# Expert phase: LayerNorm applied by VectorE with one operation a row tile, instead of by ScalarE with scale and bias

**Profiler page.** One profiled execution on the slowest core, in us unless ns is written; L12 is line 12 of the kernel. 1 busy time (PEld: TensorE's weight loads), 2 busy tenths in 40 slices (PEclk: granted clock), 3 DMA queues, 4 the chain that ended last, 5 costly groups with the idle time before them and its releaser, 6 DMA issues. The chain is left out here.

```text
span 1410.1 us, 15224 instructions
## 1 busy us (share of the span) xinstructions
PE 1045.4 (74%) x4327; PEld 788.9 (56%) x4327; DVE 759.8 (54%) x1740; ACT 468.1 (33%) x949; POOL 260.6 (18%) x324
## 2 busy tenths in 40 slices
PE   2656309577773297696895968777898989899998
PEld 1545305367672276485774855544565656556665
DVE  2444555267665465443434426565656766675555
ACT  1222102167775322232322322333433234333222
POOL 0122157534445463000000010000000000000000
PEclk8666555589997555555555558898989999999999
DMA  7000025455555421000000000000000000000000
GB/s 251 8 7 0 10 96 182 140 141 151 152 156 155 150 64 43 7 20 20 10 26 2 19 7 1 8 8 8 8 0 1 1 8 9 16 0 8 0 8 8
DMA packets 67178, 67.34 MB, mean 48 GB/s; under 512 B 7931, under 2 KB 51763, under 8 KB 66868
## 3 DMA queue, kind: packets, MB, share of 16 engines
q1 hardware_dynamic: 63028, 58.30, 13.7%
q0 software_dynamic: 4096, 8.40, 2.0%
HBM read 45.48 MB, written 21.18 MB: 47 GB/s over the span
## 5 line engine op out<-in xcount | busy, mean ns | idle before, releaser
L1422 ACT ACTIVATE s<-ps 128x512 f32<-128x512 f32 x180 | 107.3, 596 | 297.1 <-PE ps L144 297.0
L1364 PE MATMUL ps<-h,d 128*128 128x512 f32 x360 | 190.2, 611 | 4.1 <-ACT sum_b L1445 3.5
L1468 DVE TENSOR_TENSOR h<-s,ps 128x512 f32<-128x512 f32 x180 | 122.8, 682 | 112.1 <-ACT s L1422 102.2
L1809 PE MATMUL ps<-v,pt 128*128 128x9 f32 x512 | 120.1, 365 | 14.4 <-ACT pt L1763 14.4
L1809 PEld LDWEIGHTS ps<-v,pt 128*128 128x128 f32 x512 | 113.9, 327 | 24.8 <-ACT pt L1763 19.1
L1473 DVE TENSOR_TENSOR h<-h,ps 128x512 f32<-128x512 f32 (+1 forms) x160 | 109.9, 687 | 18.8 <-PE ps L1345 4.3
L1719 DVE TENSOR_REDUCE mx<-ps 128x4 f32<-128x512 f32 x64 | 44.2, 691 | 93.9 <-PE ps L1791 92.7
L1760 ACT ACTIVATE e<-e 128x512 f32<-128x512 f32 x64 | 40.3, 630 | 140.7 <-DVE e L1723 140.7
L274 POOL TENSOR_TENSOR e_hl<-e_h,e_hh 128x320 fp32r<-128x320 f32 x64 | 68.2, 1067 | 97.6 <-ACT e_hh L270 97.5
L1364 PEld LDWEIGHTS ps<-h,d 128*128 128x128 f32 x360 | 70.1, 196 | 23.9 <-ACT sum_b L1445 4.8
L1345 PE MATMUL ps<-wT,selh 128*128 128x512 f32 x97 | 74.4, 767 | 6.7 <-DVE h L1473 6.2
(11 more groups left out here) (414 smaller groups left out, 2483.8 us busy)
## 6 DMA issues: line engine op xcount, KB each, us to landing
e_rgu<-in_w SPq DMA_DIRECT2D x32, 256.0 KB, 2.7
slot_in<-zero SPq DMA_DIRECT2D x16, 320.0 KB, 4.0
l_keys<-k SPq DMA_DIRECT2D x16, 256.0 KB, 2.5
e_rdn<-in_w SPq DMA_DIRECT2D x32, 128.0 KB, 2.7
k3m<-l_keys SPq DMA_DIRECT2D x16, 256.0 KB, 2.6
e_rows<-slot_in SPq DMA_DIRECT2D x32, 112.0 KB, 2.1
slot_out<-e_out SPq DMA_DIRECT2D x32, 112.0 KB, 2.2
raw_w<-in_w SPq DMA_DIRECT2D x9, 352.0 KB, 3.7
```

Of the source, the lines that this page charges most:

```text
L1364: pe.matmul(out[:], w[0:m, n * P:(n + 1) * P], k.h[p % line.SLOTS_H][0:m, :], start=first, stop=last, skip_group_check=True).then_inc(line ...
L1422: self.eng.activation(k.s[g][0:m, :], k.gu[g][0][0:m, :], ACT.Silu).then_inc(line.silu, 1)
L1468: v.tensor_tensor(hid, k.s[g][0:m, :], k.gu[g][1][0:m, :], ALU.mult).then_inc(line.gu_free, 1)
L1809: last = pe.matmul(k.ps[5][:, c:c + KD], k.pt[:, tile[q]], k.v9[j % 2][:, h, :], start=True, stop=True)
```

**Old kernel.**

| what | us |
|---|---|
| median of 3 runs (lowest, highest) | 1412.05 (1409.66, 1414.34) |
| the profiled execution, its own time | 1411.93 |
| its span in the trace | 1410.1 |
| TensorE busy over the span | 1045.4 (74%) |
| VectorE busy | 759.8 (54%) |
| ScalarE busy | 468.1 (33%) |
| GpSimd busy | 260.6 (18%) |
| expert phase: TensorE idle until ScalarE's xn, at L1528 and at L1985 | 37.9 and 10.7 |
| the same phase: VectorE idle until ScalarE's xn, at L1932 | 3.6 |

**Computes.**

```python
def _layernorm(x, axis=-1, eps=1e-05):
    m = jnp.mean(x, axis=axis, keepdims=True)
    v = jnp.var(x, axis=axis, keepdims=True)
    return (x - m) / jnp.sqrt(v + eps)
...
    x = x + jnp.tanh(g_ffn[1]) * _L1_ffn_ref(_layernorm(x, axis=-1), ...)
    x = x + jnp.tanh(g_xattn[2]) * _L2_xattn_ref(_layernorm(x, axis=-1), ctx_1024, L2_xattn_W, L2_xattn_b)
    x = x + jnp.tanh(g_ffn[2]) * _L2_ffn_ref(_layernorm(x, axis=-1), ...)
    x = x + jnp.tanh(g_xattn[3]) * _L3_xattn_ref(_layernorm(x, axis=-1), ctx_1024, ctx_1024, 128)
    x = x + jnp.tanh(g_ffn[3]) * _L3_ffn_ref(_layernorm(x, axis=-1), ...)
```

**Modification.** The class NormByScale goes, and the phase uses Norm, its base class. VectorE now gives the statistics, does the blocks of the point (as `meanwhile`), waits for the reciprocal root, and subtracts the mean and multiplies in one operation for each of the four row tiles. GpSimd no longer makes minus mean times the root; ScalarE has no part in the norm. The numbers of ROUNDS stay.

```diff
-class NormByScale(Norm):
-    def vector(self, v, n, x, meanwhile=None):
-        k = self.k
-        for j in range(T):
-            v.bn_stats(k.st6[:, j, :], x[j])
-        v.drain()
-        for j in range(T):
-            last = v.bn_aggr(k.mv[:, j, :], k.st6[:, j, :])
-        last.then_inc(self.stats, 1)
-
-    def pool(self, g, n):
-        k = self.k
-        g.wait_ge(self.stats, n + 1)
-        g.tensor_tensor(k.ve[:], k.mv[:, :, 1], k.eps4[:], ALU.add)
-        g.tensor_tensor(k.neg[:], k.mv[:, :, 0], k.minus[:], ALU.mult).then_inc(self.eps, 1)
-        g.wait_ge(self.eps, n + 1)
-        g.tensor_tensor(k.rs[:], k.ve[:], k.mhalf[:], ALU.pow).then_inc(self.rstd, 1)
-        g.wait_ge(self.rstd, n + 1)
-        g.tensor_tensor(k.nb[:], k.neg[:], k.rs[:], ALU.mult).then_inc(self.shift, 1)
-
-    def scalar(self, act, n, x):
-        k = self.k
-        act.wait_ge(self.shift, n + 1)
-        for j in range(T):
-            last = act.activation(self.xn[:, j, :], x[j], ACT.Identity, scale=k.rs[:, j:j + 1], bias=k.nb[:, j:j + 1])
-        last.then_inc(self.ready, 1)
...
-    norm = NormByScale(k, "f_norm", k.xn)
+    norm = Norm(k, "f_norm", k.xn)
...
-            g.memset(k.minus[:], -1.0)
-            g.drain()
...
             def normed(c, n, point):
-                norm.vector(v, norm_at(c, n), rows_of(c))
-                part.fill(point)
+                norm.vector(v, norm_at(c, n), rows_of(c), lambda: part.fill(point))
...
                 part.fill("norm")
-                norm.scalar(act, norm_at(c, (1, 3, 5)[l]), rows_of(c))
                 gate.scalar(act, part, c, l)
...
                 part.fill(("norm2", "norm4")[l])
-                norm.scalar(act, norm_at(c, (2, 4)[l]), rows_of(c))
```

More of the change, by code:

```diff
@@ L187, in pool @@
         g.tensor_tensor(k.rs[:], k.ve[:], k.mhalf[:], ALU.pow).then_inc(self.rstd, 1)
-class NormByScale(Norm):
-    def __init__(self, k, name, xn):
-        super().__init__(k, name, xn)
-        self.shift = k.sem(name + "_shift")
-    def vector(self, v, n, x, meanwhile=None):
-        k = self.k
-        for j in range(T):
-            v.bn_stats(k.st6[:, j, :], x[j])
-        v.drain()
-        for j in range(T):
-            last = v.bn_aggr(k.mv[:, j, :], k.st6[:, j, :])
-        last.then_inc(self.stats, 1)
-    def pool(self, g, n):
-        k = self.k
-        g.wait_ge(self.stats, n + 1)
-        g.tensor_tensor(k.ve[:], k.mv[:, :, 1], k.eps4[:], ALU.add)
-        g.tensor_tensor(k.neg[:], k.mv[:, :, 0], k.minus[:], ALU.mult).then_inc(self.eps, 1)
-        g.wait_ge(self.eps, n + 1)
-        g.tensor_tensor(k.rs[:], k.ve[:], k.mhalf[:], ALU.pow).then_inc(self.rstd, 1)
-        g.wait_ge(self.rstd, n + 1)
-        g.tensor_tensor(k.nb[:], k.neg[:], k.rs[:], ALU.mult).then_inc(self.shift, 1)
-    def scalar(self, act, n, x):
-        k = self.k
-        act.wait_ge(self.shift, n + 1)
-        for j in range(T):
-            last = act.activation(self.xn[:, j, :], x[j], ACT.Identity, scale=k.rs[:, j:j + 1], bias=k.nb[:, j:j + 1])
-        last.then_inc(self.ready, 1)
 class Blocks:
@@ L2083, in program @@
         k.mask, k.c8 = k.q16[0], k.q8[1]
-        k.neg, k.nb, k.minus = (sb(n, [P, T]) for n in ("neg", "nb", "minus"))
         k.r1, k.r2 = sb("r1", [P, T]), sb("r2", [P, T])
```

**After the run.** New time over old: 1.0106, so slower.

The changed kernel takes 1425.76 us (median of 4 runs, 1424.78 to 1427.75), the kernel before 1410.86 us beside it. The ratio is 1.0106, with a 95% interval from 1.008 to 1.0132: slower, by 14.9 us. The span of the profiled execution grew from 1410.1 to 1423.7 us. ScalarE's busy time fell by 32.0 us (468.1 to 436.1), GpSimd's by 6.5 us (260.6 to 254.1), VectorE's rose by 22.5 us (759.8 to 782.3): less work on these three engines in sum, more time.

A forecast was written before the change was run, and what follows sets the result against it. The prediction took each expert-phase norm's chain, with TensorE waiting for xn, to bound the kernel. Minus 5, plus 8 and plus 6 us made about 9 us slower: 1420 us, 8 in 10 between 1410 and 1432.

The forecast's parts named there:

- Seven norms with no block or one gain 0.75 us each, minus 5 us: First pair's norms, GpSimd last: xn ready near 983.8 instead of 984.52, 0.75 us saved each, minus 5 us.
- VectorE's four operations take at most 1.37 us: Applying each norm after the root: VectorE takes four times 0.34, at most 1.37 us, until xn is ready.
- Six norms come 1.4 us later, seven 0.9 us: Points with two or three blocks: VectorE comes late behind its last product; plus 8 and plus 6 us.
- the second kind: Seven norms at points with two or three blocks, xn predicted 0.9 us later each, plus 6 us.
- A little more if TensorE's longer stops lower its granted clock: Second pair: longer TensorE stops may lower its clock and add a little to the 9 us; no size given.
- The other side: later waits shrink by what this one grows: Late points have unseen slack, only seven early gains remain: about 1405 us; faster by over 0.3% given 0.11.

**Why the prediction was right in its direction, and too small in size.**

The main cause: an in-order engine applied the norm too late in its own program. At points with two or three blocks of fill work ScalarE could apply it after its last silu; VectorE, as the change wrote it, only after the products that follow that silu. With the same operations moved on VectorE from behind the last block of the point to behind the first, the kernel took 1393.1 us, where the changed kernel took 1425.8 and the one before 1412.5 in the comparison with it (1410.9 beside the changed kernel). Neither VectorE's 22.3 us of new work nor the smaller chain on GpSimd decides it; the place does. In the five norms that lost most, 14.7 us together, 7.0 us are xn coming later, and 7.7 us are TensorE running at a lower granted clock behind the longer stops.

Point by point:

- **Seven norms with no block or one gain 0.75 us each, minus 5 us.** Right in size for a norm: two stretches with one such norm each, at nearly the same granted clock (0.82 before, 0.85 and 0.83 after), fell from 11.84 to 11.09 and from 11.81 to 11.04 us. The stretch that holds four of them fell from 76.4 to 70.7 us, 5.7 where four times 0.75 is 3.0; the rest came with a clock that rose from 0.86 to 0.91, on which the forecast of minus 5 had not counted. With VectorE for the first pair alone the kernel was 7.9 us faster, but its trace has a better clock in that pair than the changed kernel with the same program there (0.90 against 0.88, 4.5 us less), so the 7.9 is not a price of the norms alone.
- **VectorE's four operations take at most 1.37 us.** They take 1.12: 343 ns each, but about 0.26 us from start to start. ScalarE's took 1.65, at 479 ns each. The Trainium skill, page "ScalarE: Activation LUTs", section "What ACT_TABLE_LOAD costs", gives 280 ns and 0.833 ns an element for an operation with a bias read through a pointer, and 93 ns more for a scale read so: an estimate of 480 ns for 128 elements, and the trace agrees with 479.
- **Six norms come 1.4 us later, seven 0.9 us.** These 13 norms are the ones with two or three blocks at the point. Right in size for the last nine. At full clock in both kernels one norm's stretch grew from 13.18 to 14.45 us. The second pair's stretch of five such norms (from 1050 to 1189 us in the kernel before) took 139.0 us before, and 146.0 in the changed kernel with TensorE kept at work in its stops, both at a granted clock of 0.99: 1.4 us a norm. The four of the second kind lost 3.9 us, 0.96 each, at clocks of 0.95 and 0.96. So 10.9 us for these nine. The other four (in the stretches from 840 to 865 and from 985 to 1050 us of the kernel before) lost 1.9 us in sum, where the forecast has 4.1; the clock moved there too (0.61 to 0.66 in the first), so why is not shown.
- **A little more if TensorE's longer stops lower its granted clock.** This is the term that was mis-sized. It had no number of its own in the sum and was worth about 7.7 us: that stretch of five norms fell from 153.8 us in the changed kernel to 146.0 when eight useless matmuls filled each stop, and its clock rose from 0.94 to 0.99. The Trainium skill, page "TensorE: Matmul & The Clock Gate", section "HAM oscillation — how this bites in real kernels", counts half of the time at the lower level as lost. By that, an estimate from the clocks is 6% of 153.8 less 1% of 146.0, 7.8 us, give or take 1 us for the rounding of the clocks; the trace agrees.
- **The other side: later waits shrink by what this one grows.** It did not happen in the second pair: the lost 1.27 us of a norm were still there at the next transposes, and the losses added up.

The bookkeeping, from the traces: minus 5.2 us up to the transposes of the eleventh of the 20 norms (7.1 gained with the seven early norms, clock included, and 1.9 lost with four late ones), plus 10.9 us for the nine norms behind it, plus 7.7 us for the clock, is 13.4 of the 13.6 us between the spans of the two profiled executions. The medians differ by 14.9; the forecast of 1420 stood for about 9. On the first eleven norms the forecast was about 4 us too slow in sum, and that hid as much of the clock's price in the total.

What stays open: how much a kernel of before would gain from the same useless matmuls. That wasn't tried; the stretch of five norms is where it matters least, since its clock was 0.99 already. Each kernel has one trace, so how much the clock of a stretch varies from one execution to the next is not shown either.

**What to carry to other kernels.**

When work moves from one in-order engine to another, price its place in the new engine's program before its duration: here a shorter operation (1.12 against 1.65 us) made the kernel slower because it stood behind one or two blocks too many, and 33 us lay between two places in one program. Look for the first place where its inputs are ready (here the reciprocal root, done 2.3 us ahead of the end of the second block at 1129.44) and put it there. And give TensorE's stops a price of their own: here five stops that each grew by 1.3 us cost 7.0 us by xn coming later and 7.7 us more in the clock of the work behind them.

**What the runs showed of the hardware.**

The granted clock fell after some of TensorE's stops of 2.4 to 2.5 us and not after others, and in two places (from 1146.41 and from 1184.16 us) it fell while TensorE was already at work again. The timeline of the changed kernel behind a stop of 2.52 us:

```profile
1145.23 0.63 PE L1494 MATMUL ps<-const,xn 128*128 128x128 f32 x4 [2.52 <-DVE xn L178]
1145.62 0.48 PE L142 MATMUL ps<-xdl,w1h 128*128 128x512 f32 x1
1145.94 0.40 PE L143 MATMUL ps<-xdh,w1l 128*128 128x512 f32 x1
1146.17 0.42 PE L144 MATMUL ps<-xdh,w1h 128*128 128x512 f32 x1
1146.41 0.61 PE L142 MATMUL ps<-xdl,w1h 128*128 128x512 f32 x1
1146.82 0.63 PE L143 MATMUL ps<-xdh,w1l 128*128 128x512 f32 x1
```

From 1145.94 the matmuls start 0.23 us apart (2.4 GHz), from 1146.41 on 0.41 us (1.2 GHz), 1.2 us after the start of the transposes that ended the stop. The stretch from 1130.75 to 1145.20, behind a stop of 2.42 us, shows a granted clock of 1.00 throughout. In the kernel before, the stops at these two points were 1.12 and 1.22 us, and the clock of the two stretches from 1130.28 to 1176.01 was 1.00. So the cost of a stop is not read from the stop alone, but from the matmuls behind it.
